# Attention scores from full 128-row matmuls per head instead of 64-row tiles per pair of heads

## The chip, the cores and the metric

The kernel runs on one core of one Trainium2 chip. The metric is the device time of one execution in microseconds.

## The reference

A block of cross-attention and a mixture-of-experts feed-forward, in fp32, on x of 32 batches x 112 tokens x 256, with a context of 32 x 375 x 192:

```
h   = layernorm(x)
q   = h @ Wq;  k = ctx @ Wk;  v = ctx @ Wv            # 8 heads of 64
s   = q @ k^T * 64**-0.5                              # per batch and head: 112 x 375
x   = x + concat(softmax(s) @ v) @ Wout + bout
x   = x + experts(layernorm(x))                       # 8 experts, top 2, and a shared one
```

The change touches the attention part alone: how s is made.

## The kernel before

Attention takes 26 to 720 us of the execution, the experts the rest. It goes through the 32 batches in 16 turns of two; a turn has 16 head slots, s = 0 to 15, eight for the even batch and eight for the odd one. The first and the last turn are written out, those between are a loop. Precision comes from splitting each fp32 operand into a rounded part `_hi` and a residual `_lo`; a product is then hi x hi + hi x lo + lo x hi.

Each engine walks the slots in one fixed order of its own, held together by counting semaphores:

- TensorE, slot s: in even slots the scores of heads s and s + 1 (L874 to L880), into the two banks `S_BANK`; the early units of the slot; the three transposes of the probabilities of slot s - 2 (L907); the late units; in even slots the value product of heads s - 4 and s - 3 into `O_BANK` (L923).
- VectorE: in even slots the two maxima `neg_max` (L730); the late units of slot s - 1; the reciprocal of the row sum of slot s (L742); in odd slots `oT_lo` (L747, L749); early units; `pT_lo` of slot s - 2 (L757). In slot 1 the statistics of the next two batches, in slot 4 their normalisation.
- ScalarE: the exponential of slot s with its row sum (L600); early units; `pT_hi` of slot s - 2 (L615); late units; in even slots `oT_hi` (L589, L590).
- GpSimd: the scaling of the probabilities of slot s (L513), the split of `v`, of expert weights, and small pieces.

The units are the projections for the batches to come: `c0`, `c1` transpose the context, `k0` to `k3` make the keys of two heads each, `v0` to `v2` the values, `xt0`, `xt1` transpose the input, `q0`, `q1` make the queries of four heads for both batches, `wout` is the output projection. TensorE makes a unit in one of three banks `U_BANK`, ScalarE copies it out as `_hi` (L568 to L577), VectorE subtracts to get `_lo` (L672 to L689), and the bank is free for the unit three later (`bank_before`). The tables say which slot issues which unit, as (early, late):

```
EVEN = [([], ["c0", "c1"]), ([], ["q1", "k0"]), ([], ["k2"]), ([], ["k1", "v0"]),
        ([], ["wout"]), ([], ["v2", "xt0"]), ([], ["xt1"]), ([], ["v1", "k3"])]
ODD = [([], ["c0", "c1"]), ([], []), ([], ["k0"]), (["v1"], []),
       ([], ["v0", "k3"]), ([], ["q0"]), ([], ["v2", "k2"]), (["wout"], ["k1"])]
```

Two heads of 64 channels share the 128 partitions: head 2m in rows 0 to 63 of `q_hi[:, m]` and `k_hi[:, m]`, head 2m + 1 in rows 64 to 127. The scores of a pair are three products, each of two matmuls with 64 rows of contraction on the two halves of the array and into different banks. They wait for the exponential of slot s - 1. Before the first turn a `PROLOGUE` makes the units of batch 0, with `k0` to `k3` in a row.

## Time and profile before

| | |
|---|---|
| median of 3 runs | 1276.33 us (1275.72 to 1277.05) |
| the profiled execution | 1277.05 us, span 1275.4 us |
| TensorE matmul busy | 1165.7 us, 91% |
| TensorE weight load busy | 1014.8 us, 80% |
| GpSimd busy | 802.0 us, 63% |
| VectorE busy | 748.1 us, 59% |
| ScalarE busy | 671.6 us, 53% |
| mean granted TensorE clock | 0.957 |

Busy time is the time in which an engine had an instruction running, over the whole span; the shares in the attention part are higher than these. Matmuls are pipelined, so what a matmul costs is the distance from its start to the next start, not its duration. In the profile PE is TensorE, DVE is VectorE, ACT is ScalarE and POOL is GpSimd; a number with L is a line of the kernel.

### The profile page before, as it was taken

The page shows a single profiled execution, that of the slowest core. Times are in us where ns is not written, and L with a number is a line of the kernel's source. Part 1 is how long each engine was busy: PE and PEld are TensorE (multiplying, and loading weights), DVE is VectorE, ACT ScalarE, POOL GpSimd, SP SyncE. Part 2 cuts the span into 40 slices and gives each one's busy share as a digit, 9 for nine tenths or more (in the row PEclk, how much of TensorE's full clock was granted, in tenths as well). Part 3 has the DMA queues.
Part 4 walks back from the last instruction along what each step waited for, and adds up shares of the span by engine and source line. Part 5 has one row for each costly group of instructions (what it writes and reads, how often), then busy time and mean ns, then how long its engine had stood idle before and what let it go on. Part 6 is the DMA issues. An engine that isn't in the chain of part 4 may idle for free. (4 is left out here: it accounts for less than half of the span.)

```text
span 1275.4 us, 27342 instructions
## 1 busy us (share of the span) xinstructions
PE 1165.7 (91%) x7710; PEld 1014.8 (80%) x7710; DVE 748.1 (59%) x2147; ACT 671.6 (53%) x1743; POOL 802.0 (63%) x867
## 2 busy tenths in 40 slices
PE   5989999999999999999998789996989999999792
PEld 4778888888888888888887678885878888888582
DVE  4667787778777877777777456565433333343231
ACT  4667776777677767776775342331233343433240
POOL 4778977897789778977897435654124444443241
PEclk9989999999999999999999689997999999999796
DMA  4213132213221322132214282212163354336634
GB/s 128 82 38 104 51 120 92 96 51 120 92 97 51 120 91 97 51 120 89 99 32 155 79 315 93 104 64 105 50 240 59 55 129 82 56 58 188 196 52 132
DMA packets 77104, 128.47 MB, mean 101 GB/s; under 512 B 18816, under 2 KB 63696, under 8 KB 72880
## 3 DMA queue, kind: packets, MB, share of 16 engines
q1 hardware_dynamic: 62256, 102.80, 23.9%
q0 software_dynamic: 14784, 24.84, 9.7%
q8 instruction: 37, 0.61, 0.2%
q14 instruction: 27, 0.22, 0.1%
HBM read 77.81 MB, written 53.48 MB: 103 GB/s over the span
## 5 line engine op out<-in xcount | busy, mean ns | idle before, releaser
L513 POOL TENSOR_TENSOR probs<-probs,inv_sum 112x375 f32<-112x375 f32 x256 | 208.9, 817 | 97.6 <-DVE inv_sum L742 97.6
L1186 POOL DMA_INDIRECT z_scratch<-stage,to_row x63 | 100.8, 1599 | 202.9 <-DMA z_scratch<-stage,to_row 102.6
L600 ACT ACTIVATE probs<-bank,neg_max 112x375 f32<-112x375 f32 x256 | 147.2, 575 | 126.7 <-DVE neg_max L730 123.5
L1432 DVE TENSOR_TENSOR hT_lo<-bank,hT_hi 128x512 fp32r<-128x512 f32 x91 | 62.9, 691 | 236.9 <-ACT hT_hi L1230 231.0
L730 DVE TENSOR_REDUCE neg_max<-bank 112x1 f32<-112x375 f32 x256 | 127.7, 541 | 32.5 <-PE bank L878 32.1
L907 PE MATMUL bank<-ident,probs 112*125 112x112 f32 x768 | 138.8, 291 | 7.7 <-POOL probs L513 7.7
L757 DVE TENSOR_TENSOR pT_lo<-bank,pT_hi 125x336 fp32r<-125x336 f32 x256 | 129.5, 506 | 27.1 <-ACT pT_hi L615 20.7
L907 PEld LDWEIGHTS bank<-ident,probs 112*125 112x125 f32 x768 | 107.2, 191 | 42.5 <-issue 24.4
L1224 ACT ACTIVATE stage<-bank 128x512 f32<-128x512 f32 x91 | 54.4, 598 | 154.9 <-PE bank L1496 152.7
L479 POOL TENSOR_TENSOR v_lo<-v_raw,v_hi 125x512 fp32r<-125x512 f32 x96 | 123.5, 1287 | 7.5
L615 ACT ACTIVATE pT_hi<-bank 125x336 fp32r<-125x336 f32 x256 | 113.4, 443 | 12.8 <-PE bank L907 12.8
L796 PE MATMUL bank<-pT_hi,v_hi 125*128 125x224 f32 x384 | 110.4, 287 | 2.0 <-DVE pT_lo L757 2.0
L476 POOL TENSOR_TENSOR v_hi<-v_raw,one 125x512 fp32r<-125x512 f32 x96 | 100.1, 1043 | 13.8 <-ACT v_raw L577 13.8
L796 PE MATMUL bank<-pT_hi,v_lo 125*128 125x224 f32 x384 | 106.7, 278 | 0.0
L1494 PE MATMUL bank<-ring,xr_hi 128*128 x252 | 106.3, 422 | 0.1
L796 PE MATMUL bank<-pT_lo,v_hi 125*128 125x224 f32 x384 | 106.1, 276 | 0.0
L1495 PE MATMUL bank<-ring,xr_hi 128*128 x252 | 100.0, 397 | 0.0
L1496 PE MATMUL bank<-ring,xr_lo 128*128 x252 | 100.0, 397 | 0.0
L742 DVE RECIPROCAL inv_sum<-row_sum 112x1 f32<-112x1 f32 x256 | 41.2, 161 | 92.8 <-ACT probs L600 92.7
L1177 POOL DMA_DIRECT2D xg<-x_sorted_scratch x63 | 66.7, 1059 | 33.3 <-issue 33.3
L688 DVE TENSOR_TENSOR k_lo<-bank,k_hi 128x376 fp32r<-128x376 f32 x128 | 69.3, 543 | 24.7 <-ACT k_hi L574 24.7
L1555 PE MATMUL bank<-ring,hT_hi 128*128 x504 | 78.2, 299 | 1.8 <-issue 1.0
(263 smaller groups left out, 3400.6 us busy)
## 6 DMA issues: line engine op xcount, KB each, us to landing
w_split_scratch<-stage SPq DMA_DIRECT2D x16, 1536.0 KB, 5.7
ring<-w_split_scratch SPq DMA_DIRECT2D x16, 1536.0 KB
stage<-in_L_ffn_W SPq DMA_DIRECT2D x48, 256.0 KB, 3.1
ctx_in<-in_ctx SPq DMA_DIRECT2D x32, 281.2 KB
xg<-x_sorted_scratch POOLq DMA_DIRECT2D x63, 136.0 KB, 3.5
x_in<-in_x SPq DMA_DIRECT2D x16, 224.0 KB, 4.0
x_res<-in_x SPq DMA_DIRECT2D x32, 112.0 KB, 3.1
x_scratch<-x SPq DMA_DIRECT2D x32, 112.0 KB, 1.9
```

Of the source, the lines that this page charges most:

```text
L476: pool.tensor_tensor(v_hi[b][:, t, :], v_raw[at_v][:], one[0:KR, :].to_broadcast([KR, INNER]), ALU.mult).then_inc(v_hi_ready, 1)
L479: pool.tensor_tensor(v_lo[b][:, t, :], v_raw[at_v][:], v_hi[b][:, t, :].bitcast(F32), ALU.subtract).then_inc(v_ready, 1)
L513: pool.tensor_tensor(probs[:, s % 4, :], probs[:, s % 4, :], inv_sum[:, s:s + 1].to_broadcast([N, M]), ALU.mult).then_inc(probs_ready, 1)
L600: act.activation(probs[:, s % 4, :], S_BANK[s % 2][0:N, 0:M], ACT.Exp, bias=neg_max[:, s:s + 1], accum_out=row_sum[:, s:s + 1]).then_inc(e ...
L615: act.activation(pT_hi[:, (t // 2) % 2, :, t % 2, :], PT_BANK[t % 2][0:KR, 0:KT * N].rearrange("p (t n) -> p t n", t=KT), ACT.Copy).then_i ...
L730: dve.tensor_reduce(neg_max[:, s + n:s + n + 1], S_BANK[n][0:N, 0:M], AX.X, ALU.max, negate=True).then_inc(max_ready, 1)
L757: dve.tensor_tensor(pT_lo[:, (t // 2) % 2, :, t % 2, :], PT_BANK[t % 2][0:KR, 0:KT * N].rearrange("p (t n) -> p t n", t=KT), pT_hi[:, (t / ...
L796: mm = pe.matmul(o, lhsT, rhs, start=(n == 0), stop=(n == len(pairs) - 1))
L907: mm = pe.transpose(PT_BANK[t % 2][0:KR, kt * N:(kt + 1) * N], probs[:, t % 4, kt * KR:(kt + 1) * KR], ident[0:N, 0:N])
L1186: pool.indirect_dma_start(out=z_dram[:, :], out_offset=bass.IndirectOffsetOnAxis(ap=to_row[:, j:j + 1], axis=0), in_=y_sb[j % 3], in_offse ...
L1494: pe.matmul(o, hi, whi, start=(k == 0), stop=False)
L1495: pe.matmul(o, hi, wlo, start=False, stop=False)
```

## The change

The queries get a place of 128 rows for every head. `q_hi` of a head stands in both halves; `q_lo` stands in the head's own half, with zeros in the other, written once before the loop. The keys of a head are one tile `keys`: `k_hi` in the head's own half and `k_lo` in the other. Two full matmuls then make a head's scores: q_hi against (k_hi, k_lo), and (q_lo, 0) against the same. To write these layouts ScalarE copies a key unit in two instructions and a query unit in four, and VectorE takes two for each. The scores are made one head per slot, and wait for the exponential of slot s - 2; the maximum is taken one per slot.

```diff
--- before.py
+++ after.py
@@ -249,9 +249,8 @@
 
 
 
-        q_hi, q_lo = sb("q_hi", [128, HEADS // 2, 2, N], F32R), sb("q_lo", [128, HEADS // 2, 2, N], F32R)
-        k_hi = [sb(f"k_hi{i}", [128, HEADS // 2, ME], F32R) for i in range(2)]
-        k_lo = [sb(f"k_lo{i}", [128, HEADS // 2, ME], F32R) for i in range(2)]
+        q_hi, q_lo = sb("q_hi", [128, HEADS, 2, N], F32R), sb("q_lo", [128, HEADS, 2, N], F32R)
+        keys = [sb(f"keys{i}", [128, HEADS, ME], F32R) for i in range(2)]
         v_hi = [sb(f"v_hi{i}", [KR, KT, INNER], F32R) for i in range(2)]
         v_lo = [sb(f"v_lo{i}", [KR, KT, INNER], F32R) for i in range(2)]
         v_raw = [sb(f"v_raw{i}", [KR, INNER]) for i in range(2)]
@@ -268,7 +267,7 @@
         ctx_loaded = [sem("ctx_loaded0"), sem("ctx_loaded1")]
         res_loaded = [sem("res_loaded0"), sem("res_loaded1")]
         norm_consts, ident_zero = sem("norm_consts"), sem("ident_zero")
-        zeros_ready = sem("zeros_ready")
+        zeros_ready, q_zeros = sem("zeros_ready"), sem("q_zeros")
         ident_ready = sem("ident_ready")
         aw_in = {kind: sem(f"aw_in_{kind}") for kind in "kvqo"}
         aw_hi = sem("aw_hi")
@@ -317,12 +316,13 @@
             return (count_of(p, odd, last, name, "v"),
                     (count_of(p if isinstance(p, int) else 1, odd, last, name, "v") - 1) % 2)
 
-        def heads_of(name):
-
-            return slice(2 * int(name[1]), 2 * int(name[1]) + 2)
-
-        def ps_q(ps):
-            return ps[:, 0:2 * N2].rearrange("p (m b n) -> p m b n", m=2, b=2)
+        def heads_of(name, half):
+
+            first = 4 * int(name[1]) + half
+            return slice(first, first + 3, 2)
+
+        def ps_q(ps, rows):
+            return ps[rows, 0:2 * N2].rearrange("p (m b n) -> p m b n", m=2, b=2)
 
         def rounds(eng, body):
 
@@ -569,9 +569,16 @@
                 elif name == "c1":
                     act.activation(cT_tail[:, 0:M], ps[:, 0:M], ACT.Copy).then_inc(unit_hi, 1)
                 elif name[0] == "q":
-                    act.activation(q_hi[:, heads_of(name), :, :], ps_q(ps), ACT.Copy).then_inc(unit_hi, 1)
+                    for half in range(2):
+                        rows, heads = slice(64 * half, 64 * half + 64), heads_of(name, half)
+                        for to in (slice(0, 64), slice(64, 128)):
+                            last = act.activation(q_hi[to, heads, :, :], ps_q(ps, rows), ACT.Copy)
+                    last.then_inc(unit_hi, 1)
                 elif name[0] == "k":
-                    act.activation(k_hi[b][:, int(name[1]), :], ps[:, 0:ME], ACT.Copy).then_inc(unit_hi, 1)
+                    for half in range(2):
+                        rows = slice(64 * half, 64 * half + 64)
+                        last = act.activation(keys[b][rows, 2 * int(name[1]) + half, :], ps[rows, 0:ME], ACT.Copy)
+                    last.then_inc(unit_hi, 1)
                 elif name[0] == "v":
                     wait(act, v_ready, n_v - 2)
                     act.activation(v_raw[at_v][:], ps[0:KR, :], ACT.Copy).then_inc(unit_hi, 1)
@@ -680,13 +687,18 @@
                     dve.tensor_tensor(cT_tail[64:128, 0:M], ps[64:128, 0:M], cT_tail[64:128, 0:M].bitcast(F32),
                                       ALU.subtract).then_inc(unit_done, 1)
                 elif name[0] == "q":
-                    heads = heads_of(name)
-                    dve.tensor_tensor(q_lo[:, heads, :, :], ps_q(ps), q_hi[:, heads, :, :].bitcast(F32),
-                                      ALU.subtract).then_inc(unit_done, 1)
+                    for half in range(2):
+                        rows, heads = slice(64 * half, 64 * half + 64), heads_of(name, half)
+                        last = dve.tensor_tensor(q_lo[rows, heads, :, :], ps_q(ps, rows),
+                                                 q_hi[rows, heads, :, :].bitcast(F32), ALU.subtract)
+                    last.then_inc(unit_done, 1)
                 elif name[0] == "k":
-                    m = int(name[1])
-                    dve.tensor_tensor(k_lo[b][:, m, :], ps[:, 0:ME], k_hi[b][:, m, :].bitcast(F32),
-                                      ALU.subtract).then_inc(unit_done, 1)
+                    for half in range(2):
+                        rows, other, h = (slice(64 * half, 64 * half + 64), slice(64 - 64 * half, 128 - 64 * half),
+                                          2 * int(name[1]) + half)
+                        last = dve.tensor_tensor(keys[b][other, h, :], ps[rows, 0:ME], keys[b][rows, h, :].bitcast(F32),
+                                                 ALU.subtract)
+                    last.then_inc(unit_done, 1)
 
             def residual(count, i, n_res, n_store, ps):
 
@@ -694,6 +706,13 @@
                 dve.wait_ge(res_biased, n_res)
                 wait(dve, x1_stored[i], 16 * (n_store + i))
                 dve.tensor_tensor(x1[i][:], ps[0:N, 0:D], x_res[i][:], ALU.add).then_inc(unit_done, 1)
+
+            def zero_heads(t):
+
+                for half in range(2):
+                    dve.memset(t[64 * half:64 * half + 64, :, :, :].rearrange(
+                        "p (m e) b n -> p m e (b n)", e=2)[:, :, 1 - half, :].bitcast(F32), 0.0).then_inc(q_zeros, 1)
+
 
             for t in (wk_lo, wv_lo):
                 dve.memset(t[64:128, 1, :].bitcast(F32), 0.0).then_inc(zeros_ready, 1)
@@ -707,6 +726,8 @@
                     normed(1)
                     for i in (0, 1, 4, 5):
                         split_lo(dve, i)
+                if name == "k1":
+                    zero_heads(q_lo)
                 if name[0] != "v":
                     unit(n + 1, name, 0, U_BANK[n % UNIT_BANKS])
 
@@ -724,11 +745,10 @@
                 gh = 16 * p + s
                 odd = bool(s // 8)
                 first = isinstance(p, int) and p == 0
-                if lead and s % 2 == 0:
-                    dve.wait_ge(scores_made, 8 * p + s // 2 + 1)
-                    for n in range(2):
-                        dve.tensor_reduce(neg_max[:, s + n:s + n + 1], S_BANK[n][0:N, 0:M], AX.X, ALU.max,
-                                          negate=True).then_inc(max_ready, 1)
+                if lead:
+                    dve.wait_ge(scores_made, gh + 1)
+                    dve.tensor_reduce(neg_max[:, s:s + 1], S_BANK[s % 2][0:N, 0:M], AX.X, ALU.max,
+                                      negate=True).then_inc(max_ready, 1)
 
                 if s == 0 and not first:
                     for name in ODD[7][1]:
@@ -859,25 +879,22 @@
                     kinds = HI if PROLOGUE[n - UNIT_BANKS][0] == "v" else DONE
                     before = (kinds == DONE, prologue_count(n - UNIT_BANKS + 1, kinds))
                 unit(name, 0, U_BANK[n % UNIT_BANKS], before)
+            pe.wait_ge(q_zeros, 2)
 
             def slot(p, last, s, lead):
                 gh = 16 * p + s
                 odd = bool(s // 8)
                 first = isinstance(p, int) and p == 0
                 h = s % 8
-                if lead and s % 2 == 0:
+                if lead:
 
                     if s in (0, 4):
                         pe.wait_ge(unit_done, kv_count(p, False, last, f"q{s // 4}"))
                     pe.wait_ge(unit_done, kv_count(p, odd, last, f"k{h // 2}"))
-                    wait(pe, exp_ready, gh)
+                    wait(pe, exp_ready, gh - 1)
                     i, m = int(odd), h // 2
-                    for n, (q, k) in enumerate(((q_hi, k_hi), (q_lo, k_hi), (q_hi, k_lo))):
-                        for half in range(2):
-                            rows = slice(64 * half, 64 * half + 64)
-                            mm = pe.matmul(S_BANK[half][0:N, 0:ME], q[rows, m, i, :], k[i][rows, m, :],
-                                           start=(n == 0), stop=(n == 2))
-                    mm.then_inc(scores_made, 1)
+                    product(S_BANK[s % 2][0:N, 0:ME], [(q_hi[:, h, i, :], keys[i][:, h, :]),
+                                                      (q_lo[:, h, i, :], keys[i][:, h, :])]).then_inc(scores_made, 1)
                 early, late = slots_of(p, odd, last)[h] if lead else ([], [])
 
                 def run(name):
```

## Rows read from the trace of the kernel before

**Rows 1.** Windows: a turn, its two stretches; busy us of PE, PEld, DVE, ACT, POOL; clock.
```profile
288.57:331.10 42.53, 41.49 (x304) 36.44 (x304) 31.97 (x89) 30.06 (x86) 35.51 (x39) 1.00 0.28 90
289.38:305.53 16.15, 16.15 (x121) 14.20 (x122) 13.88 (x39) 11.38 (x33) 9.92 (x14) 1.00 0.29 93
305.53:331.91 26.38, 25.34 (x183) 22.24 (x184) 18.09 (x51) 18.68 (x54) 25.58 (x26) 1.00 0.27 87
```

**Rows 2.** Timeline of TensorE, the gap of a turn; columns: start, duration.
```profile
313.76 0.42 PE L878 MATMUL bank<-k_hi,q_hi 64*112 64x376 f32 x2 [1.04 <-ACT probs L600]
```

**Rows 3.** Timeline of TensorE around one score group and a later set of transposes.
```profile
293.52 0.33 PE L796 MATMUL bank<-cT_tail,wk_hi 128*128 128x376 f32 x1
293.69 0.33 PE L796 MATMUL bank<-cT_tail,wk_lo 128*128 128x376 f32 x1
293.95 0.43 PE L878 MATMUL bank<-k_hi,q_hi 64*112 64x376 f32 x2
294.22 0.33 PE L878 MATMUL bank<-k_hi,q_lo 64*112 64x376 f32 x2
294.39 0.33 PE L878 MATMUL bank<-k_lo,q_hi 64*112 64x376 f32 x2
294.65 0.58 PE L907 MATMUL bank<-ident,probs 112*125 112x112 f32 x3
295.00 0.41 PE L796 MATMUL bank<-cT_hi,wk_hi 128*128 128x376 f32 x1
...
296.93 0.48 PE L907 MATMUL bank<-ident,probs 112*125 112x112 f32 x3
297.19 0.42 PE L796 MATMUL bank<-cT_hi,wk_hi 128*128 128x376 f32 x1
```

**Rows 4.** Timeline of ScalarE, copies of different start partitions.
```profile
333.83 0.49 ACT L570 ACTIVATE cT_tail<-bank 128x375 fp32r<-128x375 f32 x1
334.19 0.26 ACT L589 ACTIVATE oT_hi<-bank 64x112 fp32r<-64x112 f32 x1
334.46 0.26 ACT L590 ACTIVATE oT_hi<-bank 64x112 fp32r<-64x112 f32 x1
334.74 0.57 ACT L600 ACTIVATE probs<-bank,neg_max 112x375 f32<-112x375 f32 x1
```

**Rows 5.** Groups of instructions by line and shape; columns: total busy, mean ns, idle before.
```profile
L574 ACT ACTIVATE k_hi<-bank 128x376 fp32r<-128x376 f32 x128 | 62.2, 486 | 22.4 <-PE bank L796 22.1
...
L684 DVE TENSOR_TENSOR q_lo<-bank,q_hi 128x448 fp32r<-128x448 f32 x32 | 19.7, 615 | 2.5 <-ACT q_hi L572 2.5
...
L572 ACT ACTIVATE q_hi<-bank 128x448 fp32r<-128x448 f32 x32 | 17.5, 546 | 2.4 <-PE bank L796 0.7
...
L696 DVE TENSOR_TENSOR x<-bank,x_res 112x256 f32<-112x256 f32 x32 | 13.4, 418 | 3.5 <-PE bank L796 3.0
```

**Rows 6.** Timeline of VectorE in the turn of rows 1.
```profile
290.30 0.54 DVE L688 TENSOR_TENSOR k_lo<-bank,k_hi 128x376 fp32r<-128x376 f32 x1
290.75 0.16 DVE L742 RECIPROCAL inv_sum<-row_sum 112x1 f32<-112x1 f32 x1
...
291.50 0.54 DVE L678 TENSOR_TENSOR cT_lo<-bank,cT_hi 128x375 fp32r<-128x375 f32 x1
292.07 0.55 DVE L680 TENSOR_TENSOR cT_tail<-bank,cT_tail 64x375 fp32r<-64x375 f32 x1
```

**Rows 7.** Timeline of VectorE ahead of the first scores.
```profile
1.11 0.48 DVE L699 MEMSET wk_lo<- 64x512 f32 x1 [1.11 <-PEq L1653]
...
17.84 1.46 DVE L688 TENSOR_TENSOR k_lo<-bank,k_hi 128x376 fp32r<-128x376 f32 x3
```

**Rows 8.** Timeline of TensorE, score groups of the last batch.
```profile
702.77 0.66 PE L878 MATMUL bank<-k_hi,q_hi 64*112 64x376 f32 x2 [1.57 <-ACT probs L600]
...
709.10 0.66 PE L878 MATMUL bank<-k_hi,q_hi 64*112 64x376 f32 x2 [0.77 <-ACT probs L600]
...
715.84 0.43 PE L878 MATMUL bank<-k_hi,q_hi 64*112 64x376 f32 x2 [1.08 <-ACT probs L600]
```

## Prediction

> **What bounds the kernel now.** I read the page first: it puts TensorE in front of a long, even stretch. I then took the windows of one turn of the attention loop (two batches, 16 head slots), from one score group of head 0 to the next [rows 1]. A turn is 42.53 us. TensorE is busy 41.49 of it, VectorE 31.97, ScalarE 30.06, GpSimd 35.51, all at a granted clock of 1.00. The only idle of TensorE is one gap of 1.04 us ahead of the scores of slot 10, which wait for the exponential of slot 9 [rows 2]. So TensorE ends last now, but not by much: four engines in strict order feed one another, and three of them have 7 to 12 us to spare per turn.
>
> The spare time isn't even. I split the turn where VectorE starts its maxima: from those of slots 0 and 1 to those of slots 6 and 7 it is busy 13.88 of 16.15 us, over the rest 18.09 of 26.38. GpSimd is the opposite: 9.92 of 16.15, then 25.58 of 26.38 [rows 1]. The first stretch holds VectorE's statistics, its normalisation and four of the eight key units; that is where it is nearest to being the bound.
>
> **TensorE, what is taken out.** The timeline of one score group shows six tiled matmuls in three concurrent pairs [rows 3]. A 376-column key matmul starts 0.17 after the one before it (293.52, 293.69). From the last key matmul to the first score matmul it is 0.26, so 0.09 extra; 0.27 to the second pair, 0.10 extra; 0.17 to the third; 0.26 to the transposes, 0.09 extra; and the transposes after a score group take 0.35 to the next matmul (294.65 to 295.00), against 0.26 elsewhere (296.93 to 297.19). A group so costs 3 x 0.17 plus 4 x about 0.095, 0.89 us. Its replacement is four full matmuls of 376 columns for the same two heads: 4 x 0.17 = 0.68, with no change of shape. Saved: 0.21 a group, 8 groups a turn, 1.7 us, half of it in each half of the turn. Bounds: if the extra times stay, the group costs 0.17 more instead of 0.21 less (1.4 us a turn lost); if they all go, 0.21. I take 0.21, as the extras sit only at the edges of the 64-row matmuls.
>
> The Trainium skill (TensorEngine Tiling (Array Packing), Performance Considerations) speaks against the change: a contraction of 64 rows is to be tiled by two. By that alone the group goes from three to four column passes, 0.17 us worse. The same page (Tiling Modes, Key Properties) says that changing the mode drains the engine, and with that the trace's extras go away with the tiles.
>
> **ScalarE, what is added.** A key unit becomes two copies of 64 rows, a query unit four. The trace shows what such copies cost back to back [rows 4]. Copies that both start at partition 0 overlap: 333.83 to 334.19, 0.36 for a 0.49 copy. When the start partition changes they don't: the 0.26 copy of rows 0 to 63 at 334.19 is followed at 334.46 by that of rows 64 to 127, and the next starts 0.28 later. So a key unit goes from 0.37 to about 0.49 + 0.52, plus 0.64, and a query unit from 0.44 (0.546 less the overlap) to 4 x 0.57, plus 1.8 [rows 5]. Per turn 8 x 0.64 + 2 x 1.8 = 8.7 us, into 12.5 us idle. Bounds: if they overlap, 8 x 0.37 + 2 x 1.3 = 5.6. ScalarE is then 91% busy, but its heavy slots (1 with q1 and k0, 13 with q0) are short: the worst has 4.1 us of it against 2.9 us of TensorE, and the next slots have 2.4 against 2.6 and 1.5 against 3.1. I cost that at nothing: what hides it is the two slots that the scores run ahead.
>
> **VectorE, what is added.** A key residual becomes two instructions, reading one half and writing the other. Unheld, a 0.54 instruction gives way after 0.45 (290.30 to 290.75). With a change of start partition it is 0.57 (291.50 to 292.07, the second on rows 64 to 127) [rows 6], and ScalarE's rows show that what follows an upper half waits as well: about 0.11 each. A key unit has three such edges (into the first half, between the halves, out of the second): 0.45 + 3 x 0.11 + another 0.45 is 0.79 more than before. A query unit has two: its 0.62 gives way after 0.53, and 0.53 + 0.22 is 0.75 more [rows 5]. The lower bound, with no edge held, is 0.45 and 0.53. That the first half is held at all, as only its output lies elsewhere, no row shows. The Trainium skill (VectorE: DVE Perf Modes, Two Vector instructions with no wait between them) holds an instruction when the start quadrant of an input or of the output differs from the last one in that memory; by that all three edges count, and without the first the addition would be 0.68.
>
> In the first stretch there are four key units and one query unit: 4 x 0.79 + 0.75 = 3.9 us (2.3 unheld). VectorE's idle there is 16.15 - 13.88 = 2.27. This is where the cover runs out. The stretch becomes 13.88 + 3.9 + 0.45 = 18.2 us, 2.1 longer. The 0.45 is a wait that stays, ahead of the reciprocal of slot 5, where an exponential (0.57 and its readout) is covered only by a residual of 0.42 [rows 4, 5]. The late one is then pT_lo of slot 3, for which the value product of slot 6 waits, and TensorE stands still behind it, with transposes and units of slots 6 and 7 queued. In the same way k0 of slot 1 and v0 of slot 3 wait for the bank or operand that a VectorE unit gives back.
>
> In the second stretch VectorE adds 4 x 0.79 + 0.75 to 18.09, and fits in 26.38. TensorE gets its 0.84 there. The gap at slot 10 doesn't go: the scores of slot 10 now wait only for slot 8, but k0 and the value product behind them wait for c1's residual and pT_lo of slot 7, and these now come after the maximum of slot 9 in VectorE's order. I take 0.25 of the 1.04 as gained (bounds 0 and 1.04). GpSimd's 25.58 of 26.38 lets the stretch shrink by about this much and no more. So 1.1 shorter.
>
> **Order of the scores.** One maximum per slot instead of two in even slots costs VectorE nothing in work; the odd head's scores come a slot later, covered by the two slots between an exponential and its transposes.
>
> **Sum.** Per turn +2.1 - 1.1 = +1.0; 15 turns +15. Ahead of the first scores VectorE's run of key residuals (17.84) gets 4 x 0.79, and two memsets of 896 elements a row, by the 512-element one at 0.48 about 0.85 each [rows 7]: 4.9 us, of which some 2.3 reach q0, as the chain had slack; then ScalarE's +1.8 and VectorE's +0.75 on q0: +4.8. In the last batch, with few units left, three score groups wait 1.57, 0.77 and 1.08 for the exponential just before them [rows 8]; the new order takes that away: -3.4. Total +16.4. The profiled execution took 1277.05 us (span 1275.4), 0.7 above the median of three runs, 1276.33. So 1277.05 + 16.4 - 0.7 = 1292.7, said as 1292.5. The experts' part is untouched.
>
> **Rivals.**
> A, the forecast, VectorE late in slots 0 to 5: 1284 to 1302, chance 0.49.
> B, TensorE's saving shows, faster. It decides on VectorE's addition in the first stretch: below its idle of 2.27 us. With no edge held (+2.3) and half of the slot-10 gap gone: stretch one 13.88 + 2.3 + 0.45 = 16.6, +0.5; stretch two -0.84 - 0.5 = -1.3; -0.8 x 15 + 1.4 gives 1266. For it: each score group waits for one exponential less, and ScalarE and VectorE have 12.5 and 10.6 us of idle a turn that finer steps could fill [rows 1]. Against: rows 4 and 6. Chance 0.25.
> C, held, but the whole gap of 1.04 goes: +2.1 - 1.9 = +0.2, x 15 + 1.4 gives 1281, within 1275 to 1284. Against: GpSimd's 25.58 busy of 26.38. Chance 0.15, half of it within 0.2%.
> D, ScalarE's query copies aren't hidden: its 1.2 us too much in slots 1 and 13, once each on top of A where the turn is tight: +1.2 x 15 on 1292.5, 1310. Chance 0.06.
> E, the edges of the score groups don't shrink, which is the tiling page's rule without its drain: 0.17 lost instead of 0.21 gained on the four groups of stretch two, +1.5 x 15 on 1292.5, 1315. Against: rows 3. Chance 0.05.
>
> **How the numbers follow.** A measurement here can tell about 0.2%, 2.6 us. Slower: A, D, E and half of C, 0.67. Same: 0.08. Faster: B, 0.25. The range 1262 to 1308 leaves out the lower half of B and most of D and E; the forecast's own is 1284 to 1302.
>
> **What would show it.** Right: score matmuls 0.17 apart with no extra at their edges; ScalarE and VectorE each several us busier per turn; VectorE with almost no idle from the maximum of slot 0 to that of slot 6; TensorE idle ahead of a value product of slot 6 or a unit, put down to pT_lo, k_lo, q_lo or c's residual; a turn near 43.5 us. Wrong: back-to-back halves that overlap, a turn under 42.3, or TensorE without new waits.

## The result, and the profile after

The changed kernel takes 1314.52 us (median; 1313.16 to 1321.61) against 1276.69 us (1275.72 to 1279.63) for the kernel before on the same chip: ratio 1.0304, 95% interval 1.0263 to 1.0344. That is 37.8 us slower. The forecast was slower by 16.2, and the time lies outside its range. The profiled execution has a span of 1314.2 us against 1275.4.

Where the 38.8 us of span came from can be read off ScalarE's timeline, from exponentials that are 16 slots apart: the first starts at 33.29 us instead of 26.88 (+6.4); the fifteen turns from slot 0 to slot 0 add 32.9, nearly all of them 44.98 instead of 42.54; the last turn takes 47.92 instead of 46.01 (+1.9); what follows the last exponential is 2.5 shorter. The first is the start, the second the steady turn, and the second is the question. The 2.5 is no effect of the change: over the traces of the eighteen kernels of this document, whose experts' part is the same, what follows the last exponential lies anywhere between 542 and 559 us, at a granted clock between 0.92 and 0.94.

Windows of one turn of the changed kernel and of its two stretches, cut as in [rows 1] (from the maximum of slot 0 to that of slot 6, and from there to the next slot 0; columns as there):
```profile
306.71:351.70 44.99, 41.62 (x289) 38.31 (x287) 38.98 (x100) 36.01 (x101) 35.52 (x39) 1.00 0.26 85
306.71:325.27 18.56, 16.08 (x114) 14.73 (x111) 17.34 (x44) 14.24 (x40) 10.31 (x14) 1.00 0.26 84
325.27:351.70 26.43, 25.54 (x175) 23.57 (x176) 21.65 (x57) 21.77 (x61) 25.21 (x26) 1.00 0.26 86
```
VectorE is 7.0 us busier than in [rows 1], ScalarE 6.0. The first stretch went from 16.15 to 18.56, where 18.2 was forecast. The second went from 26.38 to 26.43, where 25.3 was forecast: there the forecast gain is missing. (VectorE's maxima are the marks; how far it is behind TensorE at a mark comes into the split.)

TensorE's waits of the changed kernel from 200 to 624 us, a little over nine turns (columns: us in total, times, longest):
```profile
PE bank L816 <- DVE oT_lo L769: 9.9, 9, 1.1
PE bank L816 <- DVE cT_tail L687: 9.7, 18, 0.6
PE bank L816 <- DVE pT_lo L777: 8.2, 9, 0.9
```
The wait for the exponential [rows 2] is gone. Three waits for VectorE stand in its place, 3.1 us a turn. Their places, in TensorE's timeline:
```profile
310.74 0.43 PE L816 MATMUL bank<-cT_hi,wk_hi 128*128 128x376 f32 x1 [0.61 <-DVE cT_tail L687]
...
318.93 0.37 PE L816 MATMUL bank<-wo_hi,oT_hi 128*112 128x256 f32 x1 [1.09 <-DVE oT_lo L769]
...
325.41 0.37 PE L816 MATMUL bank<-pT_hi,v_hi 125*128 125x224 f32 x1 [0.92 <-DVE pT_lo L777]
...
333.86 0.43 PE L816 MATMUL bank<-cT_hi,wk_hi 128*128 128x376 f32 x1 [0.46 <-DVE cT_tail L687]
```
They are k0 of slot 1, the output projection of slot 4, the value product of slot 6, and k0 of slot 10. Three of four lie in the first stretch, and the last one is where the old gap was. The longest, 1.09 at slot 4, is at a place that the forecast didn't name.

The scores themselves, on TensorE (start, duration):
```profile
329.02 0.33 PE L816 MATMUL bank<-cT_tail,wk_lo 128*128 128x376 f32 x1
329.19 0.33 PE L816 MATMUL bank<-keys,q_hi 128*112 128x376 f32 x1
329.37 0.34 PE L816 MATMUL bank<-keys,q_lo 128*112 128x376 f32 x1
329.54 0.48 PE L924 MATMUL bank<-ident,probs 112*125 112x112 f32 x3
```
From 329.02 to 329.54 every start is 0.17 or 0.18 after the one before it: the edges of 0.09 to 0.10 on both sides of a group in [rows 3] are gone.

VectorE in the first stretch of the changed kernel:
```profile
306.71 0.54 DVE L750 TENSOR_REDUCE neg_max<-bank 112x1 f32<-112x375 f32 x1
307.28 1.11 DVE L699 TENSOR_TENSOR keys<-bank,keys 64x376 fp32r<-64x376 f32 x2
308.42 0.16 DVE L762 RECIPROCAL inv_sum<-row_sum 112x1 f32<-112x1 f32 x1
...
312.86 0.52 DVE L750 TENSOR_REDUCE neg_max<-bank 112x1 f32<-112x375 f32 x1
313.30 1.25 DVE L692 TENSOR_TENSOR q_lo<-bank,q_hi 64x448 fp32r<-64x448 f32 x2
314.58 1.11 DVE L699 TENSOR_TENSOR keys<-bank,keys 64x376 fp32r<-64x376 f32 x2
...
324.04 0.16 DVE L762 RECIPROCAL inv_sum<-row_sum 112x1 f32<-112x1 f32 x1 [0.40 <-ACT probs L607]
...
324.85 0.51 DVE L777 TENSOR_TENSOR pT_lo<-bank,pT_hi 125x336 fp32r<-125x336 f32 x1
```
Three things are to be seen. A maximum gives way to the first half of a key after 0.57 (306.71 to 307.28), but to a query's half after 0.44 (312.86 to 313.30): the key's half reads at row 0 like the maximum and only writes at row 64. In the kernel with VectorE's halves alone, whose key halves write the rows that they read, the same pair of instructions is 0.45 to 0.46 apart. So an output that starts elsewhere is enough to hold an instruction. The Trainium skill (VectorE: DVE Perf Modes, Two Vector instructions with no wait between them) has an instruction held also when only its output starts in another quadrant than the last output into that memory, and the 0.57 agrees. Second, a key unit takes 1.14 (307.28 to 308.42) and a query unit 1.28 (313.30 to 314.58), as the forecast had them. Third, after an idle at 301.55 no row of VectorE has one until 324.04. The last row is the pT_lo for which the value product at 325.41 waits.

ScalarE's copies of the units of slot 1 in the changed kernel:
```profile
310.58 2.19 ACT L575 ACTIVATE q_hi<-bank 64x448 fp32r<-64x448 f32 x4
312.79 0.97 ACT L580 ACTIVATE keys<-bank 64x376 fp32r<-64x376 f32 x2
313.79 0.58 ACT L607 ACTIVATE probs<-bank,neg_max 112x375 f32<-112x375 f32 x1
```
Four query copies take 2.21 to the next start, two key copies 1.00.

VectorE ahead of the first scores, where [rows 7] has three key residuals in 1.46:
```profile
20.10 0.81 DVE L713 MEMSET q_lo<- 64x896 f32 x1 [0.24 <-issue]
20.93 3.39 DVE L699 TENSOR_TENSOR keys<-bank,keys 64x376 fp32r<-64x376 f32 x6
```
A window of the same trace, ahead of the first query matmul, in which TensorE makes a value unit (the granted clock is the 0.50, which is 1.2 GHz):
```profile
24.69:26.97 2.28, 2.28 (x8) 1.79 (x6) 0.60 (x2) 0.36 (x1) 1.94 (x2) 0.50 0.02 3
```
The same five matmuls took 1.27 in the kernel before (21.42 to 22.69), at a granted clock of 1.00. The clock was at 1.2 GHz from 23.6 to 27.0 us, after TensorE had waited 1.06 and 2.09 us for VectorE's key residuals.

And TensorE in the last batch, in place of the waits for exponentials of [rows 8]:
```profile
756.94 0.37 PE L816 MATMUL bank<-pT_hi,v_hi 125*128 125x224 f32 x1 [2.17 <-DVE pT_lo L777]
...
761.93 0.37 PE L816 MATMUL bank<-pT_hi,v_hi 125*128 125x224 f32 x1 [1.30 <-DVE pT_lo L777]
```

### The profile page after: what moved, and what is told of

It reads as the page before. It is cut to its first block and busy times, and to the rows that moved or that the text cites. A ratio compares the mean times of both kernels' runs of the same rounds, so it can differ in the third digit from the quotient of the medians.

```text
span 1314.2 us, 27203 instructions
## 1 busy us (share of the span) xinstructions
PE 1171.0 (89%) x7454; PEld 1048.1 (80%) x7454; DVE 862.4 (66%) x2309; ACT 767.5 (58%) x1967; POOL 802.0 (61%) x867
## 5 line engine op out<-in xcount | busy, mean ns | idle before, releaser
L699 DVE TENSOR_TENSOR keys<-bank,keys 64x376 fp32r<-64x376 f32 x256 | 140.1, 547 | 7.0
L750 DVE TENSOR_REDUCE neg_max<-bank 112x1 f32<-112x375 f32 x256 | 137.9, 539 | 8.8 <-PE bank L816 8.8
L924 PE MATMUL bank<-ident,probs 112*125 112x112 f32 x768 | 127.3, 275 | 7.0 <-POOL probs L513 6.9
L924 PEld LDWEIGHTS bank<-ident,probs 112*125 112x125 f32 x768 | 119.7, 192 | 16.2 <-POOL probs L513 14.0
L580 ACT ACTIVATE keys<-bank 64x376 fp32r<-64x376 f32 x256 | 122.0, 477 | 8.9 <-PE bank L816 6.6
L816 PEld LDWEIGHTS bank<-pT_hi,v_hi 125*128 125x128 f32 x384 | 74.5, 194 | 31.6 <-DVE pT_lo L777 30.8
L816 PE MATMUL bank<-keys,q_hi 128*112 128x376 f32 x256 | 90.5, 354 | 2.6 <-issue 2.4
```

The costliest lines, as they stand in the source:

```text
L580: last = act.activation(keys[b][rows, 2 * int(name[1]) + half, :], ps[rows, 0:ME], ACT.Copy)
L699: last = dve.tensor_tensor(keys[b][other, h, :], ps[rows, 0:ME], keys[b][rows, h, :].bitcast(F32), ALU.subtract)
L750: dve.tensor_reduce(neg_max[:, s:s + 1], S_BANK[s % 2][0:N, 0:M], AX.X, ALU.max, negate=True).then_inc(max_ready, 1)
L816: mm = pe.matmul(o, lhsT, rhs, start=(n == 0), stop=(n == len(pairs) - 1))
L924: mm = pe.transpose(PT_BANK[t % 2][0:KR, kt * N:(kt + 1) * N], probs[:, t % 4, kt * KR:(kt + 1) * KR], ident[0:N, 0:N])
```

## The experiments

Sixteen kernels ran. The whole time of the kernel before moves by up to 1.3% from run to run on one chip (1263 to 1279 us), and its median a little from chip to chip, so each ratio is against runs of the kernel before on the same chip. The sharper measure is the turn: the mean distance of exponentials 16 slots apart over the third to the fourteenth turn, which agree within 0.1 us, but for the versions with transfers (within 0.3 to 2.9 us) and the one with the late units ahead (0.8). The granted clock is 1.00 over these turns except in two kernels: the late units ahead (0.91 from 270 to 620 us) and the first form with transfers (0.94 from 214 to 612 us), so a part of the 58.4 and the 46.84 comes with TensorE at 1.2 GHz for some us of a turn.

| kernel | turn, us | ratio (95% interval) |
|---|---|---|
| before | 42.54 | 1 |
| after | 44.98 | 1.0304 (1.0263 to 1.0344) |
| before + VectorE's halves | 43.59 | 1.0108 (1.0032 to 1.0185) |
| before + ScalarE's halves | 43.37 | 1.0085 (1.005 to 1.012) |
| before + ScalarE's halves, queries alone | 42.53 | 0.999 (0.9955 to 1.0026) |
| before + ScalarE's halves, keys alone | 42.88 | 1.0034 (1.0005 to 1.0063) |
| after, pair order | 44.01 | 1.0164 (1.0098 to 1.0231) |
| after, half the key residuals | 43.76 | 1.011 (1.0046 to 1.0173) |
| after, late units ahead of the maximum | 58.4 | 1.1943 (1.1835 to 1.2051) |
| TensorE's part alone, pair order | 41.37 | 0.9812 (0.9743 to 0.9881) |
| TensorE's part alone, single order | 42.42 | 1.0001 (0.9963 to 1.004) |
| TensorE's part, pairs, maxima single | 42.38 | 0.9998 (0.9962 to 1.0033) |
| TensorE's part, pairs + VectorE's halves | 43.00 | 1.0019 (0.9993 to 1.0046) |
| TensorE's part, pairs + ScalarE's halves | 42.57 | 0.9958 (0.9925 to 0.999) |
| key halves by transfers, first form | 46.84 | 1.0472 (1.0432 to 1.0511) |
| second form | 42.40 | 0.9992 (0.9964 to 1.002) |
| third form | 41.56 | 0.993 (0.9905 to 0.9956) |
| fourth form | 41.47 | 0.9869 (0.9831 to 0.9907) |

**The halves alone, in the kernel before.** VectorE's:
```diff
-                    dve.tensor_tensor(k_lo[b][:, m, :], ps[:, 0:ME], k_hi[b][:, m, :].bitcast(F32),
-                                      ALU.subtract).then_inc(unit_done, 1)
+                    for half in range(2):
+                        rows = slice(64 * half, 64 * half + 64)
+                        last = dve.tensor_tensor(k_lo[b][rows, m, :], ps[rows, 0:ME],
+                                                 k_hi[b][rows, m, :].bitcast(F32), ALU.subtract)
+                    last.then_inc(unit_done, 1)
```
and the query residual likewise.

> The kernel before with VectorE's residual of each key and query unit as two 64-row instructions into the same tiles; nothing else. Theory V (VectorE's extra instructions are the cause): a key unit costs two edges and a second 0.45, +0.67, a query unit +0.75, so 3.4 us more between the maxima of slots 0 and 6, where VectorE had 2.27 idle: that stretch goes from 16.15 to about 17.7, the turn from 42.53 to about 44, the time to 1276 + 15 x 1.5 + 3 = about 1301. Theory O (the order by single slots is the cause): the order is that of before, so no more than 1282. Theory S (ScalarE's copies): also no more than 1282.

ScalarE's (the key copy in two, the query copy in four, the two extra ones into a spare tile):
```diff
-                    act.activation(k_hi[b][:, int(name[1]), :], ps[:, 0:ME], ACT.Copy).then_inc(unit_hi, 1)
+                    for half in range(2):
+                        rows = slice(64 * half, 64 * half + 64)
+                        last = act.activation(k_hi[b][rows, int(name[1]), :], ps[rows, 0:ME], ACT.Copy)
+                    last.then_inc(unit_hi, 1)
```

> The kernel before with ScalarE's copy of a key unit in two 64-row instructions and of a query unit in four, two of them into a spare tile that nothing reads; VectorE and TensorE as before. Theory V: ScalarE's 8.2 us more per turn mostly fit its 12.5 idle; 1276 to 1286, most of it the 1.75 us on q0 ahead of the first scores. Theory S: the query copies of slots 1 and 13 delay an exponential once each, +1.2 or more a turn, 1295 or more. Theory O: 1276 to 1280.

VectorE's halves add 1.05 us a turn, where 1.5 was expected, and the stretch between the maxima of slots 0 and 6 is 17.19, where 17.7 was. ScalarE's add 0.83, less than theory S had and more than the other two. This 0.83 is what the forecast had at nothing. Two more kernels split it, each with one kind of ScalarE's copies in halves and the other whole.

> The kernel before with ScalarE's query copies in four (two into a spare tile), key copies in one. With both split the turn was 43.37 against 42.54. If the long query units in slots 1 and 13 make ScalarE late, 43.0 to 43.3; if it is the sixteen more key copies, 42.54 to 42.7.

> The kernel before with ScalarE's key copies alone in two halves of 64 rows, queries as they were. The halves of keys and queries together made the turn 43.37, those of queries alone 42.53. If the two add without interaction, this gives 43.37. If the query copies matter only beside the halved key copies, less: 42.8 to 43.2.

The query copies alone cost nothing (42.53), though they are the longest run of copies in the turn; the key copies alone cost 0.34. Together it is 0.83, so the two interact, as the second guess had it. The traces show where. ScalarE around k0's copy in slot 10 and the exponential of slot 11, and TensorE's scores of slot 12, in the kernel before:
```profile
316.42 0.48 ACT L574 ACTIVATE k_hi<-bank 128x376 fp32r<-128x376 f32 x1
...
317.49 0.57 ACT L600 ACTIVATE probs<-bank,neg_max 112x375 f32<-112x375 f32 x1
...
318.32 0.43 PE L878 MATMUL bank<-k_hi,q_hi 64*112 64x376 f32 x2
```
and with the key copies in halves:
```profile
317.56 0.96 ACT L576 ACTIVATE k_hi<-bank 64x376 fp32r<-64x376 f32 x2
...
319.09 0.57 ACT L603 ACTIVATE probs<-bank,neg_max 112x375 f32<-112x375 f32 x1
...
319.81 0.43 PE L881 MATMUL bank<-k_hi,q_hi 64*112 64x376 f32 x2 [0.27 <-ACT probs L603]
```
Between copy and exponential neither row of ScalarE has an idle. The exponential comes 1.53 after the start of the copy instead of 1.07, and TensorE waits for it ahead of the scores. Laid side by side with the turn of the kernel before, TensorE loses 0.34 at this place and less than 0.05 anywhere else. With the query copies in halves too it loses 0.16 more at the scores of slot 4 and 0.27 at xt0, which waits for VectorE's normalised input; there ScalarE has no idle from the query copies of slot 1 on to the exponential of slot 4.

**Pair order, and half the residuals.** The changed kernel with its scores and maxima in pairs, as before:
```diff
-                if lead:
-                    dve.wait_ge(scores_made, gh + 1)
-                    dve.tensor_reduce(neg_max[:, s:s + 1], S_BANK[s % 2][0:N, 0:M], AX.X, ALU.max,
...
+                if lead and s % 2 == 0:
+                    for n in range(2):
+                        dve.wait_ge(scores_made, gh + n + 1)
+                        dve.tensor_reduce(neg_max[:, s + n:s + n + 1], S_BANK[n][0:N, 0:M], AX.X, ALU.max,
...
```
and TensorE makes both heads' scores in even slots.

> The changed kernel with the order of before: scores and maxima of two heads together in even slots, waiting for the exponential of slot s - 1; layouts and full matmuls as changed. Theory O: back near 1276 plus the longer start, 1282 or less. Theory V: VectorE's work is the same, the turn stays near 45 us or gets longer, 1305 to 1330. If the finer order is what limits the loss, it is above 1320.

The turn is 0.97 shorter than that of the changed kernel, and the ratio lies between what theory O and theory V had. So the single order costs about a microsecond, and the rest of the loss stays. In its turn TensorE waits less for VectorE, and the wait for the exponential is back, at slot 10 and also at slot 12:
```profile
346.23 0.45 PE L817 MATMUL bank<-cT_hi,wk_hi 128*128 128x376 f32 x1 [0.25 <-DVE cT_tail L687]
...
354.42 0.37 PE L817 MATMUL bank<-wo_hi,oT_hi 128*112 128x256 f32 x1 [0.30 <-DVE oT_lo L770]
...
367.53 0.43 PE L817 MATMUL bank<-keys,q_hi 128*112 128x376 f32 x1 [0.99 <-ACT probs L607]
...
372.84 0.43 PE L817 MATMUL bank<-keys,q_hi 128*112 128x376 f32 x1 [0.70 <-ACT probs L607]
```
In the next kernel, the changed one, VectorE issues only the first of its two key residuals (`for half in range(1)`); that of the odd heads is left out and stays zero.

> The changed kernel with only the first of VectorE's two key instructions: the k_lo of the odd heads is left out and stays zero (set once ahead of the loop). Theory V: VectorE loses 0.57 plus an edge on eight units a turn, the stretch between the maxima of slots 0 and 6 goes from 18.56 to about 16, and TensorE's shorter scores show: turn 41.3 to 42.3, time 1262 to 1278. Theory O: VectorE doesn't matter, 1305 or more. Theory S: ScalarE still has its copies, 1300 or more.

Eight instructions fewer a turn give 1.22 back. VectorE's length of work is on the path, but not alone: theory V had 41.3 to 42.3, and the turn is 43.76.

**TensorE's part alone.** The new score products, with ScalarE's and VectorE's instructions whole, as in the kernel before. The odd head's rows are then not placed for its product, but TensorE's work is that of the change:
```diff
+                    act.activation(keys[b][:, 2 * int(name[1]), :], ps[:, 0:ME], ACT.Copy).then_inc(unit_hi, 1)
...
+                    dve.tensor_tensor(keys[b][:, h + 1, :], ps[:, 0:ME], keys[b][:, h, :].bitcast(F32), ALU.subtract)
```

> The changed kernel with TensorE's part of the change alone: four full score matmuls a pair, but ScalarE and VectorE each write a key or query unit in one 128-row instruction as before (so the keys and queries hold other heads' halves and the scores are not the reference's), and scores and maxima in pairs. A turn took 42.54 us before and 44.01 with the whole layout in pair order. If the saving of 0.21 us a group is real and reaches the end, the turn is 40.9 (1.7 less); if GpSimd's chain takes over it is 41.2 to 41.8; if the edges around a score group don't go with the tiles, it is 43.9. Time by the first 1250, by the second 1260, by the third 1297.

> As e5, but with scores and maxima one head per slot, as changed. Two readings of the 0.97 us a turn that this order cost on the whole layout (44.98 against 44.01). If it costs because a maximum now stands ahead of residuals in a VectorE queue that is already late, then with the light queue it costs little: turn within 0.3 of e5's, or shorter, as a score waits for one exponential less. If the order itself costs, the turn is 0.9 or more above e5's.

In pairs TensorE's part saves 1.16 us a turn. In the single order it saves 0.11: the order costs 1.05 here, with no half instruction anywhere. TensorE's one wait in pair order, at the scores of slot 10:
```profile
347.12 0.43 PE L804 MATMUL bank<-keys,q_hi 128*112 128x376 f32 x1 [0.99 <-ACT probs L600]
```
and its waits in the single order, at the value product of slot 6, the transposes and k0 of slot 10:
```profile
349.62 0.37 PE L803 MATMUL bank<-pT_hi,v_hi 125*128 125x224 f32 x1 [0.67 <-DVE pT_lo L764]
...
357.05 0.58 PE L911 MATMUL bank<-ident,probs 112*125 112x112 f32 x3 [0.16 <-POOL probs L513]
...
357.98 0.43 PE L803 MATMUL bank<-cT_hi,wk_hi 128*128 128x376 f32 x1 [0.35 <-DVE cT_tail L680]
```
The value product of slot 6 and k0 of slot 10 are two of the places where the changed kernel waits. The gap at slot 10 didn't close, it changed its releaser, and a new one opened at slot 6. Of the two readings of the single order the second holds: it costs as much when VectorE's queue is light.

**Which engine's order.** Pair order with TensorE's part alone, and one edit, VectorE's maxima one in each slot (the diff of the pair order backwards, on VectorE only).

> TensorE's part alone in pair order (turn 41.37; scores not those of the reference) with one change: VectorE takes one maximum in every slot, at its head, in place of two in even slots. TensorE still makes its scores in pairs. The single order of scores and maxima together cost 1.05 (42.42). Theory 1 (the cost comes from VectorE's order: the maximum of the odd slot stands ahead of the residuals of the odd slots, which come 0.55 later, and the exponential of the odd slot comes later too, so the pairs of scores wait longer for it): turn 42.2 or more, with waits for the exponential in several even slots. Theory 2 (it comes from TensorE's order, the scores of the odd slot being late): turn 41.4 to 41.6.

The turn is 42.38, 1.01 longer, with TensorE's program untouched. The first theory holds: VectorE's order alone costs this much. TensorE waits at the scores of slots 6 and 10:
```profile
387.07 0.42 PE L803 MATMUL bank<-keys,q_hi 128*112 128x376 f32 x1 [0.23 <-ACT probs L600]
...
396.03 0.43 PE L803 MATMUL bank<-keys,q_hi 128*112 128x376 f32 x1 [1.17 <-ACT probs L600]
```
With a maximum at the head of an odd slot, the odd head's exponential starts a slot later and the residuals of that slot come after the maximum. Here it is the exponential for which TensorE waits, while with TensorE's scores single as well it is VectorE's residuals. That both versions cost the same, 1.01 and 1.05, is measured; that the one cause carries over to the other set of waits is argued.

**The opposite order.** The changed kernel, with VectorE's late units ahead of the maximum of the next slot (the blocks of code told by their names):
```diff
-                (maximum of slot s)
                 (late units of slot s - 1)
+                (maximum of slot s)
```

> The changed kernel; VectorE does the late units of slot s - 1 ahead of the maximum of slot s instead of behind it. TensorE waits for c1's residual ahead of k0 in slots 1 and 10, and for wout's operand in slot 4. If a maximum in front of residuals is what costs, the turn falls from 44.98 to 44.0 to 44.6. If the exponentials, now later by a unit, set the pace, it is 45.0 or more.

19% slower, a part of it at the lower clock named above. VectorE's timeline shows a cause:
```profile
312.17 0.55 DVE L757 TENSOR_REDUCE neg_max<-bank 112x1 f32<-112x375 f32 x1
313.45 0.17 DVE L762 RECIPROCAL inv_sum<-row_sum 112x1 f32<-112x1 f32 x1 [0.73 <-ACT probs L607]
```
The late units are what covers the exponential between a maximum and its reciprocal. Without them VectorE stands 0.73 us in such a slot, and all that it owes comes later. The maximum belongs at the head of a slot, and the cost of the single order can't be had back by this move.

**Where the halves cost, once TensorE is faster.**

> TensorE's part alone in pair order (turn 41.37) with VectorE's halves of keys and queries added, ScalarE's copies whole; the tiles of scores are not those of the reference (the odd head's rows are not placed). It locates the 0.75 us by which the pair-order version (44.01) is over the sum of its parts. If the parts add, 41.37 + 1.05 = 42.42. If VectorE's halves cost more once TensorE is faster, up to 43.1.

> The same with ScalarE's halves of keys (2 copies) and queries (4 copies) added, VectorE's instructions whole; scores again not those of the reference. If the parts add, 41.37 + 0.83 = 42.20. If ScalarE's halves cost more once TensorE is faster, up to 42.95. If VectorE's one and this one are both at their sums, the excess of 0.75 comes only when both stand together: a key unit's two chains in a row.

On TensorE's part VectorE's halves add 1.63 (43.00) and ScalarE's 1.20 (42.57), each above its price over the kernel before (1.05 and 0.83). Both together, the pair-order version, add 2.64, which is 0.76 more than 1.05 and 0.83. So this excess isn't between the two kinds of halves: each alone costs more as soon as TensorE is faster. With ScalarE's halves it is the exponential again: from 200 to 624 us TensorE waits 16.5 us for it, 9.9 without them.

**The same products without the key halves.** ScalarE and VectorE handle a key unit in one instruction each, into buffers, and four transfers on SyncE's queue place the halves. Scores and maxima are in pairs, and the queries stay in halves as changed:
```diff
+                for h, to, t, rows in ((0, low, k_hi[:, m, :], low), (0, high, k_lo[m], low),
+                                       (1, high, k_hi[:, m, :], high), (1, low, k_lo[m], high)):
+                    sp.dma_start(keys[i][to, 2 * m + h, :].bitcast(F32), t[rows, :].bitcast(F32)).then_inc(moved[i][m], 16)
...
-                    pe.wait_ge(unit_done, kv_count(p, odd, last, f"k{h // 2}"))
+                    pe.wait_ge(moved[int(odd)][h // 2], 64 * (p + 1))
```

> The changed kernel with its scores and maxima in pairs, as the kernel before has them, and with the key halves moved by transfers: ScalarE copies a key unit and VectorE subtracts it in one instruction of 128 rows each, as before, into a buffer, and four transfers on SyncE's queue put the halves of 64 rows where the two full products want them. Queries stay as the change has them (ScalarE four copies, VectorE two halves); the zeroing of q_lo stands at the start of VectorE's program. Nothing is left out. The theory (TensorE's side of the change saves 1.16 us a turn, and the sixteen halved key copies and sixteen halved key residuals take it back and more): a turn of 41.4 to 41.8 us, total 17 to 21 us less than the kernel before on the same chip, ratio 0.984 to 0.987. Rival 1 (the halves matter only by their late end, and a transfer is later still): the scores of the slots wait for the transfers, turn 42.5 or more. Rival 2 (32 transfers a turn crowd out the loads of the context and the weights): TensorE waits for ctx_in, turn over 43.

The theory failed and rival 1 came true: the turn was 46.84. TensorE's one large wait, and SyncE's timeline around it:
```profile
PE bank L845 <- DMA keys<-firstT_hi: 28.3, 9, 3.2
```
```profile
347.50 0.38 SPq L411 DMA_DIRECT2D w_split_scratch<-stage  x1
...
349.93 1.38 SPq L387 DMA_DIRECT2D keys<-k_hi  x1
...
353.22 0.46 SPq L387 DMA_DIRECT2D keys<-k_hi  x1
```
The 1.5 MB store at 347.50 goes first, the four transfers behind it take up to 1.38 each to issue, and those of the key that is wanted next start at 353.22, though VectorE has done its residual at 350.47. The second form makes k1 before k2, issues the two transfers of the hi halves without waiting for VectorE, and puts the store last.

> The version with key halves moved by transfers, with its transfers made earlier. In the first one the scores of slot 2 waited up to 3.2 us for the last unit of the turn (k1), which had the 1.5 MB store of split weights ahead of it in SyncE's queue, and each of its four transfers took about 0.6 us to issue after VectorE was done. Now: k1 is made in slot 14 of the turn and k2 in slot 15 (k2 is wanted two slots later than k1), the store stands behind both, and the two transfers of the hi halves are issued as soon as ScalarE is done, ahead of VectorE's. Nothing is left out. The theory (with the sixteen halved key copies and sixteen halved key residuals gone, TensorE's 1.16 us a turn shows): turn 41.4 to 41.8, ratio 0.982 to 0.988. Rival 1 (transfers of 3 MB a turn crowd each other out, so that some scores still wait): turn 42.0 to 44. Rival 2 (the wait only moves to k2 in slot 4): TensorE waits there for the keys, turn over 43.

No key is late any more, but the turn is 42.40, in the band of rival 1, though by another transfer than a key's. GpSimd's wait in the second form, from 200 to 624 us:
```profile
POOL x_res L516 <- DMA x_res<-in_x: 53.2, 10, 5.7
```
The load of x_res now stood behind the store. The third form puts the store ahead of x1's, the load of x_res right behind that, and the transfers of k2 last. The fourth has one edit more on TensorE: in slot 10, and in the even slots behind it in the last batch, the scores of the odd slot come after the late units.

> The version with key halves moved by transfers, third form; nothing is left out. In the second one TensorE waited for no key any more, but its turn was 42.40, with waits for GpSimd's normalised probs in slots 4 and 14: GpSimd waited up to 5.7 us for x_res, whose load stood behind the 1.5 MB store of split weights in SyncE's queue. Now that store stands ahead of the store of x1, as in the kernel before, the load of x_res behind it at once, and the transfers of k2 last. The theory (the halved key instructions hold TensorE's saving back): turn 41.4 to 41.8, GpSimd's wait for x_res under 1 us, ratio 0.985 to 0.991 (the start keeps its 2.6 us for ScalarE's and VectorE's work on q0). Rival (the transfers' own load on the queues makes some other transfer late): turn 42.0 or more.

> The same, and in slot 10 TensorE makes the scores of slot 11 after k0 in place of right behind those of slot 10 (in the last batch's even slots as well): the scores of slot 10 need the exponential of slot 8 alone, and the 1.0 us for which the pair waited for that of slot 9 is filled with transposes and k0. Nothing is left out. If the wait was all that held slot 10: turn 0.8 to 1.0 us shorter than the third form, 40.4 to 40.9, ratio 0.974 to 0.981. Rival (the wait moves on, to GpSimd's probs, which is 98% busy in that half of the turn, or to VectorE's maximum of slot 11): no shorter, or under 0.4 us.

The third form has the turn that the theory names, 41.56, against 44.01 for the pair-order version, from which it differs in how the key halves are placed. So without the halved key instructions most of TensorE's saving shows. GpSimd's wait went only to this, not under 1 us:
```profile
POOL x_res L515 <- DMA x_res<-in_x: 23.0, 11, 2.2
```
Its ratio, 0.993, is just outside the 0.985 to 0.991 expected: its first scores wait 2.48 us for q_lo, and its last turn takes 49.05. The fourth form is 1.3% faster than the kernel before (0.9 to 1.7%). The wait in slot 10 is filled, as its timeline shows:
```profile
510.33 0.41 PE L845 MATMUL bank<-keys,q_hi 128*112 128x376 f32 x1
...
510.92 0.58 PE L960 MATMUL bank<-ident,probs 112*125 112x112 f32 x3
...
512.22 0.34 PE L845 MATMUL bank<-keys,q_hi 128*112 128x376 f32 x1
```
But its turn is only 0.09 shorter (41.47), where 0.8 to 1.0 was expected; the rival was right. TensorE waits instead for GpSimd's normalised rows (here its only wait over 0.1 us a turn from 200 to 624 us):
```profile
PE bank L960 <- POOL probs L543: 5.5, 10, 0.6
```
and in the two traces the rest of the gain lies in the second turn (42.33 against 44.48), the last (48.03 against 49.05) and what follows it. The second turn isn't the edit's: the granted clock is 1.00 in it in the fourth form and 0.92 in the third (1.2 GHz from 75.1 to 81.9 us). In the last turn it is 0.89 against 0.83. So how much of the 0.6% between the two ratios the edit gave is open, beyond the 1.4 us of fifteen turns.

## Why the prediction was wrong, step by step

The direction was right, and so was the mechanism of case A in the first stretch: VectorE late in slots 0 to 5, no idle in its queue there, TensorE waiting at k0 of slot 1 and at the value product of slot 6 for pT_lo. The forecast size was less than half of what came, and what it left out are two costs that it put at nothing, the order of the scores and ScalarE's halves, and a stretch that it held to be covered. One sum closes the turn: 42.54, less 1.16 for TensorE's part, plus 1.05 for the single order, leaves 2.55 for the halves to reach 44.98; in pair order they measured 2.64 by themselves (44.01 against 41.37), so the sum closes within 0.1. Against the forecast's steps:

- **TensorE's group, 0.21 saved, 1.7 a turn: near, but not all of it shows.** The starts are 0.17 apart and the edges are gone, as said. Laid side by side with the turn of the kernel before, TensorE's part alone saves 0.19 to 0.22 at six of the eight groups and about 0.1 at those of slots 10 and 12, about 1.4 in sum; a set of transposes in slot 1 loses 0.28. Over a turn it shows 1.16. The rule of the Trainium skill that changing the tile mode drains the engine (TensorEngine Tiling (Array Packing), Tiling Modes, Key Properties) fits: the extras of [rows 3] went with the tiles. Case E is refuted.
- **The order of the scores, which "costs VectorE nothing in work": failed.** It cost 1.05 on TensorE's part and 0.97 in the changed kernel, and 1.01 with VectorE's maxima alone. This is the largest single miss. The text counted VectorE's work, which is the same, and not its place: a maximum now stands ahead of c's residuals in slot 9, and k0 of slot 10 waits for them, 0.35 in TensorE's part alone and 0.46 in the changed kernel. The forecast had this wait in its second stretch, but no price for the order as a whole.
- **ScalarE's halves, "I cost that at nothing": failed.** 0.83 over the kernel before, 1.20 over TensorE's part. The cover was taken as the mean idle, 12.5 us a turn, and as the two slots that the scores run ahead. But a longer key copy makes the exponential behind it in ScalarE's queue late, and the scores wait for that (0.27 at slot 12), as the rows with key copies alone in halves show. That is in pair order; in the single order of the changed kernel ScalarE's share was not measured by itself. Case D blamed the query copies. These alone cost nothing, but 0.49 of the 0.83 comes only when they are there too.
- **VectorE's prices, 0.79 a key and 0.75 a query: right.** From maximum to reciprocal 1.71 against 0.90 (+0.81); the query 1.28 against 0.53 (+0.75). That the first half is held, which the text left open, shows in the 0.57.
- **The first stretch, 18.2: near, by luck.** It measured 18.56. TensorE's part alone in the single order has 16.88 there without a half instruction, so the order and TensorE's part together add 0.73 to the 16.15, where the forecast had nothing, and the halves of both engines add 1.68, where it had 2.1 for VectorE's alone. The two errors partly cancel.
- **The second stretch, 1.1 shorter: failed.** It grew by 0.05. The step that failed is that VectorE's addition "fits in 26.38". TensorE's part alone in the single order has 25.55 there, 0.8 shorter; the halves bring it to 26.43. VectorE is late at its end: its maximum of the next slot 0 starts 0.96 after the last score matmul of that slot (305.75 to 306.71), against 0.37 without the halves, and TensorE pays for it at k0 of slot 1, which starts 0.8 later than without the halves. Of the gap at slot 10 some came back: its 1.04 are now 0.16 for GpSimd's probs and 0.46 for c's residual. Here lies 1.15 of the 1.4 us a turn by which the forecast was too low.
- **The start, +4.8: low.** First exponential 6.4 later. The memsets (0.81 each, plus 0.24 of issue) came as priced, the residuals a little below (3.39 for three units, 1.93 more than before). The first query matmul starts 4.3 later (26.97 against 22.69), where 2.3 was forecast; 1.0 of it is the value unit ahead of it that ran at 1.2 GHz, which the forecast hadn't. ScalarE's copies and VectorE's halves on q0 added 1.6 and 0.7, near the 1.8 and 0.75 forecast.
- **The last batch, -3.4: failed.** The three waits for an exponential did go. Waits for pT_lo of 2.17 and 1.30 came at its end, and the last turn is 1.9 longer than before, at a granted clock of 0.87 against 0.85.

In the sum: the fifteen turns were forecast at +15 and measured +32.9; the start +4.8 and +6.4; the last turn -3.4 and +1.9; and 2.5 came back after the attention, which is within what that part moves by itself.

What stays open: why each kind of halves costs more over TensorE's part alone than over the kernel before, and why the last turn of the versions with transfers is 2 to 4 us longer than that of the kernel before. Neither was tried.

## What to carry to other kernels

Idle time of an engine over a turn isn't cover. Ask of each instruction that gets longer what stands behind it in its own queue, and who waits for that: ScalarE was idle for 12.5 of 42.5 us, and yet a key copy that took 0.48 longer made the exponential behind it late. An instruction that moves to another slot has a price even if its length is unchanged: look at what now stands behind it in its engine's order. And when work is moved from a full engine to a transfer, the place in the transfer queue has to be planned like that of an instruction; here it was worth 5 us a turn.

## What the runs showed of the hardware

VectorE holds an instruction whose output alone starts at another partition (0.57 instead of 0.44 after a maximum). ScalarE's copies show the same with halves: two 64-row copies of 376 columns took 1.00 us, 0.50 each, where a 128-row copy of 375 columns gives way after 0.36 [rows 4]; four 64-row copies of 448 columns took 2.21, 0.55 each. A transfer of 94 KB between tiles, 64 rows of 1504 bytes, took 0.5 to 0.6 us to issue from SyncE, and up to 1.38 us behind a store of 1.5 MB; with 32 of them a turn the fourth form's turn looks like this:
```profile
486.42:527.96 41.54, 40.74 (x288) 38.23 (x288) 34.05 (x91) 32.56 (x92) 35.62 (x39) 1.00 0.59 166
```
The transfer engines are 59% busy at 166 GB/s, against 28% and 90 GB/s in [rows 1], and GpSimd's instructions didn't get longer by it: the same 39 are busy 35.62 us, against 35.51. For the other engines the windows can't tell, as their instructions are not the same.
